# A two-batch decoder megakernel: Silu on ScalarE, stack reads by groups of heads, norms by halves, buffers of their own, a new order

## The diff under test

- The experts' gate is a Silu on ScalarE, in the table set that holds Sin, in place of a Tanh and a product on VectorE; TensorE's next gate waits for ScalarE instead of VectorE.
- Norms are computed by two halves of the columns, in PSUM banks of their own.
- The reads of the key and query stacks come by groups of heads (0 to 3, 4 to 7, 8 to 15); the maxima of heads 0 to 7 are split, turned and written while those of the other heads are computed.
- The second half of the two kernel tables PT and QT has buffers of its own, behind the end of batch 1's scores.
- TURNS and TABLES are new. TABLES has 49 loads where it had 33.

```diff
-                            pe.wait_ge(*after("dve", b, f"{d}q{k - 1}"))
+                            pe.wait_ge(*after("act", b, f"{s}{k - 1}"))
...
-                f(A(b, 4 + k % 2), own(b, 0), ACT.Tanh, (b, f"{s}{k}"), scale=0.5)
+                f(A(b, 4 + k % 2), own(b, 0), ACT.Silu, (b, f"{s}{k}"))
...
-                stt(m, A(b, 4 + k % 2), 1.0, own(b, 0), ALU.add, ALU.mult, (b, f"{d}q{k}"))
-                yield
...
+                tt(m, own(b, 1), A(b, 4 + k % 2), ALU.mult, (b, f"{d}u{k}"))
+                yield
+                if k >= shared:
...
+                    tt(m, own(b, 2), m, ALU.mult, (b, f"{d}w{k}"))
...
+            def layernorm(b, t, engine, ready, src, bias=0, whole=False):
+                for h, c in COLS:
+                    act.wait_ge(*after(engine, b, ready if whole else ready + h))
+                    f(A(b, 1)[:, c], src(h)[:, c], ACT.Square, (b, f"{t}.sq{h}"), bias=bias)
+                    yield
+                for i, (h, c) in zip(NORM_BANKS[t], COLS):
+                    act.wait_ge(*after("pe", b, f"{t}.v{h}"))
+                    f(A(b, 7)[:, c], own(b, i)[:, c], ACT.Ln, (b, f"{t}.l{h}"), scale=1.0 / D, bias=vec("eps"))
+                    yield
...
+            def turn_maxima(b, half, i):
+                pe.wait_ge(*after("dve", b, f"nl{half}"))
+                for t in range(NT):
+                    last = tr(own(b, i).bitcast(BF16)[0:3 * HEADS, 128 * t:128 * t + 128],
+                              spb[b][:, t, 3 * HEADS * half:3 * HEADS * half + 3 * HEADS], w("bf", "id"))
+                last.then_inc(*done("pe", b, f"nmt{half}"))
...
+                for n, heads in enumerate(HEAD_GROUPS[1:]):
+                    for which in "kq":
+                        stacked(which, b, 0, 6, heads, more[which, b, n])
...
+TURN0, TURN1 = len(MAXIMA) // 2 + 6, 4
...
-                        pool.wait_ge(*after("pe", "w", "kp0"))
+                        pool.wait_ge(*after("pe", 1, f"su{GROUPS * UNITS - 1}"))
```

More of the change, by code:

```diff
@@ L56, with _halves @@
 WROWS = 96
+COLS = (("a", slice(0, HT)), ("", slice(HT, T)))
+NORM_BANKS = {"h1": (0, 1), "h4": (1, 2), "ln1": (1, 2), "ln2": (1, 2), "f1": (0, 3), "ln3": (1, 0), "ln4": (1, 3),
+              "lnf": (3, 0), "lno": (3, 1), "ln5": (3, 2), "ln6": (1, 0), "lnf.c": (2, 1), "ln5.c": (0, 1)}
+def _halves(*names):
+    return [n + h for n in names for h, _ in COLS]
 def _ln(t):
-    return [f"{t}.sq", f"{t}.l", f"{t}.r"]
+    return _halves(f"{t}.sq", f"{t}.l", f"{t}.r")
 def _pick(t):
@@ L104, with _maxima_parts, _with @@
 LAG = YT_LAG - UNITS + 1
+def _maxima_parts():
+    n = len(MAXIMA) // 2
+    out = MAXIMA[:n]
+    for i, part in enumerate(("nh0", "nr0", "nm0", "nl0")):
+        out += [part, MAXIMA[n + i]]
+    return [*out, *MAXIMA[n + 4:], "nh1", "nr1", "nm1", "nl1"]
+def _with(steps, at, step):
+    return [*steps[:at], step, *steps[at:]]
 _ATT_PE = [x for n in range(GROUPS * UNITS + LAG)
@@ L110 @@
                                                                    if n >= YC_LAG and (n - YC_LAG) % UNITS == 0 else [])]
+MAXIMA = [f"mx{h}.{u}" for h in PAIRS for u in "ABCDE"]
+HEADS = NH // 2
+TURN0, TURN1 = len(MAXIMA) // 2 + 6, 4
+HEAD_GROUPS = [slice(0, 4), slice(4, 8), slice(8, NH)]
 SPLIT = ["kk", "qq", "kr", "qr", "kl", "ql"]
@@ L115, in _experts @@
 def _experts(p, n, shared):
-    return [[f"{p}{x}{k}" for x in ("q", "u", "w") if x != "w" or k >= shared] for k in range(n)]
+    return [[f"{p}{x}{k}" for x in ("u", "w") if x != "w" or k >= shared] for k in range(n)]
 _E0, _E1 = _experts("h", U0, SH0), _experts("e", UB1, SH1)
@@ L131 @@
     "pe": [
-        "h1.ss", "sp0", "sp1", "sp2", "z0", "z1", "z2", "z3", "g0", "g1", "g2", "g3", *[f"sq{k}" for k in range(len(SPINS))], "rg", "h4.ss", "gr0", "gr1", "gr2", "gr3", "shr",
-        "ln1.v", "xa.s0", "xa.s1", "xa.t0", "xa.t1", "xa.o", "ln2.v",
+        *_halves("h1.ss"), "sp0", "sp1", "sp2", "z0", "z1", "z2", "z3", "g0", "g1", "g2", "g3", *[f"sq{k}" for k in range(len(SPINS))], "rg", *_halves("h4.ss"), "gr0", "gr1", "gr2", "gr3", "shr",
+        *_halves("ln1.v"), "xa.s0", "xa.s1", "xa.t0", "xa.t1", "xa.o", *_halves("ln2.v"),
@@ L134 @@
         "lat", "kf", "q0", "q1", "v",
[L135 to L138, removed]
+        *_with(MAXIMA, TURN0, "nmt0"), *_with(_ATT_PE, _ATT_PE.index(f"su{TURN1}"), "nmt1"), "yt", "mo",
+        *_halves("f1.ss"), "rt", *[x for k in range(U0 + 1) for x in unit_steps(k, U0, SH0, "f")],
@@ L299, in build @@
                   "sel1", "km", "kr", "tm"]}
+        more = {(w, b, n): ctx.enter_context(nc.semaphore(f"more_{w}{b}{n}"))
+                for w in "kq" for b in range(B) for n in range(len(HEAD_GROUPS) - 1)}
         stack = {(w, b): ctx.enter_context(nc.semaphore(f"stack_{w}{b}")) for w in "kqm" for b in range(B)}
@@ L496, in staged, with stacked @@
                     .then_inc(draft[which, b, "l" if part == "l" else "hm"], 16)
-            def stacked(which, b, first, last, signal, landed):
-                sp.wait_ge(draft[which, b, signal], 16 * landed)
+            def stacked(which, b, first, last, heads, signal):
                 rows_ = drafts[which, b][first:last, :].rearrange("c (d n) -> (c d) n", d=HD)
-                to = {"k": Kst, "q": Qst}[which][b][first * HD:last * HD, :, :]
-                sp.dma_start(to.rearrange("r h t -> r (h t)"), rows_).then_inc(stack[which, b], 16)
+                to = {"k": Kst, "q": Qst}[which][b][first * HD:last * HD, heads, :]
+                sp.dma_start(to.rearrange("r h t -> r (h t)"), rows_[:, T * heads.start:T * heads.stop])\
+                    .then_inc(signal, 16)
             def parts(b):
@@ L565, in hawk @@
                     pe.wait_ge(*after("dve", "w", "VF1"))
-                mean_square(b, "h1", 0, "ss")
-                yield
+                yield from mean_square(b, "h1", "ss")
                 if not b:
@@ L601, in hawk @@
                 yield
-                mean_square(b, "h4", 1, "ss")
-                yield
+                yield from mean_square(b, "h4", "ss")
                 pe.wait_ge(*after("dve", b, "xn2"))
@@ L616, in hawk @@
                 yield
-                mean_square(b, "ln1", 1)
-                yield
+                yield from mean_square(b, "ln1")
             def context_attention(b):
@@ L644, in context_attention @@
                 yield
-                mean_square(b, "ln2", 1)
-                yield
+                yield from mean_square(b, "ln2")
             def latents(b):
@@ L735, in attention @@
                 pe.wait_ge(stack["q", b], 16 * STACK_DMAS)
-                for pair in PAIRS:
-                    for u in "ABCDE":
-                        max_unit(b, pair, u)
-                        yield
-                pe.wait_ge(*after("dve", b, "nl"))
-                for i in range(NT):
-                    last = tr(own(b, 0).bitcast(BF16)[0:48, 128 * i:128 * i + 128], spb[b][:, i, :], w("bf", "id"))
-                last.then_inc(*done("pe", b, "nmt"))
-                yield
+                for n in range(len(MAXIMA)):
+                    pair = n // 5
+                    for g, heads in enumerate(HEAD_GROUPS[1:]):
+                        if n == 5 * heads.start // 2:
+                            pe.wait_ge(more["k", b, g], 16)
+                            pe.wait_ge(more["q", b, g], 16)
+                    if n == TURN0:
+                        turn_maxima(b, 0, 3)
+                        yield
+                    max_unit(b, pair, "ABCDE"[n % 5])
+                    yield
+                pe.wait_ge(*after("act", b, "nmt0"))
+                pe.wait_ge(*after("dve", b, MAXIMA[-3]))
                 pe.wait_ge(stack["m", b], 16)
                 for n in range(GROUPS * UNITS + LAG):
+                    if n == TURN1:
+                        turn_maxima(b, 1, 0)
+                        yield
+                    if n == GROUPS * UNITS // 2:
+                        pe.wait_ge(stack["m", b], 16 * 2)
                     if n < GROUPS * UNITS:
@@ L807, in first_experts @@
             def first_experts(b):
-                mean_square(b, "f1", 0, "ss")
-                yield
+                yield from mean_square(b, "f1", "ss")
                 pe.wait_ge(loads["moe0"], 16)
@@ L816, in first_experts @@
                 yield
-                yield from units(b, U0, SH0, "moe0", "sel0", E0, A(b, 2), "f", "h", "wl", "wt", A(b, 9))
-                mean_square(b, "ln3", 1)
-                yield
+                yield from units(b, U0, SH0, "moe0", "sel0", E0, A(b, 2), "f", "sl", "h", "wl", "wt", A(b, 9))
+                yield from mean_square(b, "ln3")
             def scan(b):
@@ L858, in scan @@
                         yield
-                mean_square(b, "ln4", 1)
-                yield
+                yield from mean_square(b, "ln4")
             def forward(o, p, x):
@@ L926, in state_space @@
                     yield
-                pe.wait_ge(*after("dve", b, "xt"))
```

(210 more changed lines are left out.)

222 lines of the change are left out of this document (100 added, 122 removed), and 54 rows, old and new, of tables (STEPS, TABLES, TURNS).

## What the kernel has to compute

```python
def silu(x):
    return x * jax.nn.sigmoid(x)
...
scores = jnp.einsum('bqhd,bkhd->bhqk', qq, kk) * scale
scores = jnp.where(causal[None, None], scores, jnp.finfo(scores.dtype).min)
probs = jax.nn.softmax(scores, axis=-1)
...
shared = silu(xt @ Wg_s) * (xt @ Wu_s) @ Wd_s
hmid = silu(g) * u
combined = jnp.einsum('tei,eih,te->th', hmid, Wd_r, wts)
...
K = 2.0 * jnp.einsum('dn,dnl->dl', dC, powers).real
...
x = _layernorm(x + block(x), axis=-1)   # after each of the six blocks
```

## Baseline

| what | value |
|---|---|
| time, median of 3 runs | 524.75 us (524.67 to 526.06) |
| the profiled execution: time, span | 523.02 us, 521.2 us |
| TensorE (PE) busy | 442.6 us, 85% of the span, 2045 matmuls |
| VectorE (DVE) busy | 362.8 us, 70%, 625 instructions |
| ScalarE (ACT) busy | 288.2 us, 55%, 443 instructions |
| GpSimd (POOL) busy | 127.7 us, 24%, 128 instructions |
| granted TensorE clock, mean | 0.948 |
| chain that ended last | PE 54%, DVE 23%, ACT 15%, issue 5%, DMA 2% |

### Profiler output for the unedited kernel

The page is one execution under the profiler, slowest core; times in us unless marked ns, Lnnn a source line. Parts: engine busy times, 40 slices in busy tenths (PEclk is TensorE's granted clock), DMA queues, the critical chain, the costliest instruction groups (busy, mean ns, idle before and its releaser), DMA issues.

```text
span 521.2 us, 5808 instructions
## 1 busy us (share of the span) xinstructions
PE 442.6 (85%) x2045; PEld 203.5 (39%) x2045; DVE 362.8 (70%) x625; ACT 288.2 (55%) x443; POOL 127.7 (24%) x128
## 2 busy tenths in 40 slices
PE   6979879478849989999778797778979889999996
PEld 3534423233325534343333332333645434444441
DVE  1496875548937946645988898999694462695774
ACT  5637884431125557887557968686347344722124
POOL 2100000001940009318406868656200000000000
PEclk9999999678769999999999989999989989999998
DMA  8940001830820000004000000160000000000001
GB/s 289 305 148 6 1 1 60 181 133 7 221 24 1 1 6 2 0 2 126 37 1 0 1 1 0 20 241 1 1 0 1 0 0 1 1 0 0 1 1 40
DMA packets 10279, 24.29 MB, mean 47 GB/s; under 512 B 3103, under 2 KB 7936, under 8 KB 9088
## 3 DMA queue, kind: packets, MB, share of 16 engines
q1 hardware_dynamic: 10148, 23.82, 15.4%
q10 hardware_dynamic: 102, 0.10, 0.1%
HBM read 19.88 MB, written 3.67 MB: 45 GB/s over the span
## 4 chain that ended last, share of the span: by engine, by line
PE 54%; DVE 23%; ACT 15%; issue 5%; DMA 2%; DVEq 0%; ACTq 0%
ACT AR L1071 10%; DVE AR L1398 6%; PE PS L802 6%; PE PS L780 6%; PE PS L775 6%; DVE stats L1407 4%; DVE AR L1404 4%; PE PS L705 3%; PE PS L719 3%; ACT L1067 3%; PE PS L589 3%; PE PS L553 3%; DVE AR L1719 3%; PE PS L688 2%; PE PS L870 2%
## 5 line engine op out<-in xcount | busy, mean ns | idle before, releaser
L1071 ACT ACTIVATE AR<-PS 128x512 f32<-128x512 f32 (+1 forms) x201 | 113.1, 593 | 108.9 <-PE PS L775 47.3
L2026 POOL TENSOR_TENSOR AR<-AR 128x512 f32<-128x512 f32 (+2 forms) x48 | 54.2, 1139 | 90.7 <-DVE AR L1398 68.6
L1071 ACT ACTIVATE AR<-AR 128x512 f32<-128x512 f32 (+2 forms) x72 | 43.9, 618 | 51.9 <-DVE AR L1398 34.1
L1398 DVE TENSOR_TENSOR AR<-PS,AR 128x512 f32<-128x512 f32 x74 | 50.4, 687 | 13.8 <-ACT AR L1071 6.4
L1407 DVE TENSOR_REDUCE stats<-PS 128x1 f32<-128x512 f32 (+4 forms) x88 | 43.2, 525 | 13.4 <-PE PS L691 8.1
L1404 DVE SCALAR_TENSOR_TENSOR AR<-AR,PS 128x512 f32<-128x512 f32 x44 | 30.0, 683 | 21.7 <-ACT AR L1071 21.6
L1067 ACT ACT_TABLE_LOAD x33 | 42.3, 1283 | 0.6
L2119 POOL TENSOR_TENSOR RR<-KL,lags 128x512 f32<-128x512 f32 x24 | 31.0, 1324 | 46.5 <-PE PS L708 46.4
L1719 DVE TENSOR_TENSOR_SCAN AR<-PS,AR 128x512 f32<-128x512 f32 x32 | 38.9, 1217 | 2.9 <-ACT PS L1071 2.7
L705 PE MATMUL PS<-RR 100*128 100x512 bf16 (+3 forms) x128 | 31.9, 323 | 7.9 <-DMA RR<-wT 5.5
L688 PE MATMUL PS<-RR 97*128 97x512 bf16 (+3 forms) x128 | 33.4, 335 | 4.0 <-DVE stats L1407 3.1
(11 more groups left out here) (239 smaller groups left out, 768.7 us busy)
## 6 DMA issues: line engine op xcount, KB each, us to landing
RR<-in_ffn SPq DMA_DIRECT2D x1, 2688.0 KB, 9.2
RR<-in_ones SPq DMA_DIRECT2D x2, 832.0 KB
RR<-in_ones SPq DMA_DIRECT2D x2, 784.0 KB
RA<-in_moe SPq DMA_DIRECT2D x1, 1539.5 KB, 6.3
W_mla<-in_mla SPq DMA_DIRECT2D x1, 1504.0 KB, 16.4
W_late<-in_late SPq DMA_DIRECT2D x1, 1076.0 KB, 10.5
RA<-in_xa SPq DMA_DIRECT2D x1, 1056.0 KB, 8.7
RA<-in_hawk SPq DMA_DIRECT2D x1, 1024.0 KB, 10.8
```

The source lines that it names most:

```text
L1071: nc.scalar.activation(out_, in_, func, bias=bias, scale=scale).then_inc(*done("act", *step))
L1398: nc.vector.tensor_tensor(out_, a, b_, op).then_inc(*done("dve", *step))
L2026: nc.gpsimd.tensor_tensor(out_, a, b_, op).then_inc(*done("pool", *step))
```

## A guess before measuring

The prediction took TensorE to bound the kernel wherever both batches give it work, its idle time being what can be won. Terms 5 + 8 + 6 + 2 - 4 gave 17 us less, 508 us, range 496 to 524 us.

## Measured

Faster: a run takes 2.5% less time than it did.

The changed kernel takes 511.67 us (median of 4 runs, 509.70 to 513.36) where the kernel before, beside it, took 525.40 us: the ratio is 0.9753, with a 95% interval of 0.9717 to 0.9788. The profiled execution of after took 513.36 us, with a span of 511.5 us, so the two traces differ by 9.7 us. Their mean granted clocks are nearly the same, 0.948 before and 0.952 after; the other three runs of after had 0.962 to 0.970.

The account below looks back on a forecast made before the run.

Parts of the forecast that it names:

- The new order and the buffers: Middle stretch: buffers of their own and the new order fill part of TensorE's 21.6 us idle time, 2 us gained.
- The extra table loads: ScalarE: 33 loads become 49, 20.5 us more, mostly where TensorE has the other batch's work; 4 us charged.
- Silu's VectorE work: Experts' gates: 30.0 us of VectorE removed, worth 5 us for batch 1's first experts in the middle stretch, nothing where TensorE is full.
- The early maxima: Attention: turning the first half early hides the 3.79 us write and steps before it; with batch 1's write, 8 us.
- The norms by halves: About six exposed norms: halves overlap Square, TensorE, Ln and Exp, 1 us each, 6 us gained.
- The way to the other side: Loads between dependent Silu and scan steps: all 20.5 us on the path, gains only pay, 528 us; chance of slower 0.15.

## Afterwards

### Why the prediction's total held and its terms did not

The time fell from 525.40 to 511.67 us; 508 us had been forecast. **The main cause is that the order was laid anew around the structure: the same four structural parts, run in the old order, take 534.94 us, 2.3% more than the kernel before, and in the new order 2.5% less.** And the new order needs the structure: with it kept, taking out the early maxima with the grouped reads, Silu or the norms by halves one at a time gave 544.69, 530.40 and 519.21 us (ratios 1.0361, 1.0095 and 0.9911). The new order does two things: it takes the structure's table loads out of the way, and it saves time at the attention. With 23 of the loads left out, the four parts in the old order gain 1.2%; the new order gains another 1.2%.

What the parts are worth one on top of the other, as shares of the time before (1% is about 5.2 us), by the ratios measured. Their 95% intervals are 0.3 to 0.7% to either side, so the first three differences are only one to two times their uncertainty. In the third kernel a Tanh stands for the Silu and part of the gate's arithmetic is left out:

| step | ratio to before | difference |
|---|---|---|
| early maxima and grouped reads alone, old order | 1.0041 | +0.4% |
| and norms by halves, own buffers | 0.9967 | -0.7% |
| and Silu's shorter VectorE work, no extra table loads | 0.9880 | -0.9% |
| and Silu's 23 table loads | 1.0229 | +3.5% |
| and the new order, with 49 loads in all | 0.9753 | -4.8% |

Point by point:

- *The new order and the buffers were given 2 us.* This is the step that failed most. Over the same structure the order is worth 4.8%, about 25 us. About three quarters are table loads that it takes out of the way: with a Tanh where the Silu stands, the loads that it doesn't need left out and nothing else moved, the old order falls from a ratio of 1.0229 to 0.9880, and the new one stays at 0.9758, against 0.9753 with Silu. The rest, 0.9880 to 0.9758, was won at the attention: between the profiled runs of these two, which lie 10.7 us apart, the first score starts 6.3 us earlier in the new order, and the score products take 74.5 us from first to last instead of 86.6, since most of batch 1's scores now run ahead of batch 0's first experts; 9.3 of these 12.1 us are given back up to the end of the scan, where those experts come later. How much of the difference is the granted clock, 0.955 in the one trace and 0.968 in the other, is not shown.
- *The extra table loads were charged 4 us.* In the order for which they were laid, leaving out 11 of the 16 changes nothing measurable, and loads are 2.6% of the whole chain that ended last, against 2.8% in the kernel before. In the old order, which needs 23 more than the kernel before, they cost 3.5%, about 18 us, and are 7.3% of the chain. The reason is in the order of ScalarE: in the old one eight loads stand between the first and the last of batch 1's 40 score units, since a Silu of batch 0 falls between two of its exponentials and each needs a load there and one back; the new order has two there. The scores show 9.6 of the 18 us: they take 96.2 us with the loads and 86.6 without. The Trainium skill, "ScalarE: Activation LUTs", in the section on table sets, tells to batch activations by set and not by function; these runs agree, by a ratio of 1.0229 where they aren't batched against 0.9880 with the loads left out.
- *Silu's VectorE work was given 5 us.* About that much is seen where the loads are left out: 0.9967 to 0.9880 in the old order, 0.9% or about 4.6 us. In the new order Tanh and the product put back cost 3.4%, about 18 us (530.40 us, where the kernel before took 525.53 beside it), partly because TensorE then waits 8.2 us for VectorE to release the gate's bank, where it waited 1.4 us for ScalarE. The turns of those products were placed by hand, so an order laid for Tanh could do better; how well is open.
- *The early maxima were given 8 us off the end.* The mechanism was there, the price at the end was not. Alone, in the old order, they cut TensorE's waits for the split and the write from 9.1 to 1.0 us, about the 8 us forecast, but the time stays at 523.64 us against 522.26; where the saved time goes is not shown. In the new order, which counts on them, they can't be missed: with the split and the write put back behind the last maximum and the stacks read whole, the kernel takes 544.69 us. TensorE then waits 15.7 us for the write, which itself takes 10.62 us there instead of 3.79, and 7.7 us for the stacks.
- *The norms by halves were given 6 us.* About the size held: with whole norms in the new order the ratio is 0.9911 instead of 0.9753, 1.6% or about 8 us, in an order that was laid for halves; in the old order halves and buffers together are 0.7%, under 4 us. From the last expert gate to the end, where one norm stands, the two traces show 0.8 us (11.9 to 11.1), near the 1 us estimated for each exposed norm.
- *The way to the other side, all the extra loads on the path and 528 us,* is close to what the structure does in the old order: 534.94 us, though there about 18 of the 29.5 us of added loads cost time.

So the sum of 17 us came near the measured 13.7 us in part by luck: an order that was much undervalued made up for early maxima that pay nothing alone and loads that cost far more where they are badly placed. The buffers of their own were not run alone; in the trace after, GpSimd does eight of the tables' products in a row from 236.6 to 245.6 us, where it did six before, and then idles for 25.45 us, against 24.00 us before, so little seems to hang on them. The new order without the new structure was not tried: its turns wait for steps that only the new structure has, as TensorE's next gate ahead of VectorE's product.

### What to carry to other kernels

In a kernel whose engines take several programs' steps in a fixed order, a change of structure has no price of its own: here the same parts cost 2.3% in one order and gave 2.5% in another. Before a part is thrown out because it measured slower, the order is to be laid again around it, above all the order of ScalarE, where a function of another table set that falls into a foreign run costs two loads on the path. And a piece of the chain of waits tells where time is lost, not what is won at the end: a 3.79 us write was hidden, TensorE's waits around it fell by 8.1 us, and alone this gave nothing.

### What had not been expected of the hardware

All 56 table loads of the kernel with the four parts in the old order took the same time, least, median and most, in the view of that line:

```profile
L1126 ACT ACT_TABLE_LOAD  x56: 1283/1283/1283, 4.8 to 529.2; - x56
```

They stand between functions with hardly a pause; in the chain of the changed kernel the next function starts 0.02 us later:

```profile
72.44 4.10 ACT AR L1129 x7
76.55 1.28 ACT L1125
77.85 2.69 ACT AR L1129 x5
```

The Trainium skill, "ScalarE: Activation LUTs", section "What ACT_TABLE_LOAD costs", has about 1283 ns for the load, which agrees, and about 1380 ns for a drain beside it, which doesn't show in these rows: a switch here takes 1.30 us from the load's start to the next function's.

The granted clock differs between executions of one and the same kernel, and the time goes with it. With the early maxima alone in the old order, seven runs at a mean granted clock of 0.950 took 522.75 to 524.00 us, and three at 0.938 to 0.941 took 528.02 to 528.29 us. The four runs of the changed kernel follow less strictly: 513.36 us at 0.952, 511.16 at 0.962, 512.18 at 0.964 and 509.70 at 0.970.
